# Three heads of eight lose their second mask product to GpSimd, and TensorE's first halves run two parts ahead

### What is the reference?

```python
Q = relu(x @ query_kernel + query_bias)[row]
K = relu(x @ key_kernel + key_bias)[col]
att = sum(Q.reshape(-1, 8, 16) * K.reshape(-1, 8, 16), axis=-1)
smax = segment_max(att, row)          # per node and head
sexp = exp(att - smax[row])
alpha = sexp / segment_sum(sexp, row)[row]
...
```

### Which lines change?

Heads 1, 3 and 7 have no product with the mask b any more: GpSimd subtracts the mask from the rise tile instead, in f32, between the relu and the maximum. low(n) is issued before high(n - 2). The rise tiles are three instead of two (one of them in the strided pad columns, as before), and the relu of n waits for the maximum of n - 3. The queries have one buffer instead of two, loaded in two halves of four heads; two of its heads lie in the place of the identity matrix, which GpSimd makes anew at the end of the stage. The wait ahead of the next part's masks moves from the first piece of the gap mask to the first piece of mask b.

```diff
@@ -1268,14 +1268,19 @@
         tail = m.spare[:, HH * PAIRS:HH * PAIRS + 2 * P]
         minus = tail[:, 0:P]
         mx = [tail[:, P + 64 * i:P + 64 * i + 4 * HH].bitcast(F32).rearrange("p (h k) -> p h k", h=HH) for i in range(2)]
-        q = [sb2(f"q{i}", [KS, HH, P], BF16) for i in range(2)]
+        HQ = HH // 2
+        early = sb2("q", [KS, HH - 2, P], BF16)
+        late = m.ident[0:KS, :].bitcast(BF16).rearrange("p (h n) -> p h n", h=2)
+        query = lambda h: early[:, h, :] if h < HH - 2 else late[:, h - (HH - 2), :]
         far_b = [sb2(f"far_b{i}", [P, PW], BF16) for i in range(2)]
         far_gap = [sb2(f"far_gap{i}", [P, PW], BF16) for i in range(2)]
-        rise_a = sb2("rise", [P, PW], F32)
+        rises = [sb2(f"rise{i}", [P, PW], F32) for i in range(2)]
         pads = m.at[:, :, NP:ND].bitcast(F32)
+        LOWERED = (1, 3, 7)
+        LAG = 2
         sem = lambda name: c2.enter_context(nc.semaphore("max_" + name))
-        half_scored, scored, risen, maxed, far_a_made, far_b_made, far_gap_made, ready = \
-            (sem(n) for n in "half_scored scored risen maxed far_a_made far_b_made far_gap_made ready".split())
+        half_scored, scored, risen, lowered, maxed, far_a_made, far_b_made, far_gap_made, ready, ident_clear = \
+            (sem(n) for n in "half_scored scored risen lowered maxed far_a_made far_b_made far_gap_made ready ident_clear".split())
         q_loaded = [sem(f"q_loaded{i}") for i in range(2)]
         NKG = 5
         keys_loaded = [sem(f"keys_loaded{i}") for i in range(NKG)]
@@ -1286,10 +1291,13 @@
         NALL = NR * HH
 
         def rise(n, w):
-            return rise_a[:, 0:w] if n % 2 == 0 else pads[:, 0:w // 32, :]
+            return pads[:, 0:w // 32, :] if n % 3 == 2 else rises[n % 3][:, 0:w]
 
         def shaped(n, a):
-            return a if n % 2 == 0 else a.rearrange("p (b n) -> p b n", n=32)
+            return a.rearrange("p (b n) -> p b n", n=32) if n % 3 == 2 else a
+
+        def lowered_by(n):
+            return n // HH * len(LOWERED) + sum(h <= n % HH for h in LOWERED)
 
         def width(r):
             lo, hi = PARTS[r % NPT]
@@ -1318,19 +1326,20 @@
 
         @block.sync
         def _(sp):
-            def load(b, slot):
-                if b >= 2:
-                    sp.wait_ge(scored, NPT * HH * (b - 1))
-                sp.dma_start(q[slot][:, :, :], qs[0:KS, :, b * P:(b + 1) * P]).then_inc(q_loaded[slot], 16)
+            def load(b, z):
+                if b:
+                    sp.wait_ge(scored, NPT * HH * (b - 1) + HH * (NPT - 1) + HQ * (z + 1))
+                for h, n, to in ((0, HQ, early[:, 0:HQ, :]),) if z == 0 else ((HQ, HQ - 2, early[:, HQ:, :]), (HH - 2, 2, late)):
+                    sp.dma_start(to, qs[0:KS, h:h + n, b * P:(b + 1) * P]).then_inc(q_loaded[z], 16)
 
             load(0, 0)
-            for h in range(HH):
-                load_keys(sp, 0, h)
-            load(1, 1)
-            for h in range(HH):
-                load_keys(sp, 1, h)
-            for b in range(2, SB):
-                load(b, b % 2)
+            load(0, 1)
+            for part in range(NPT):
+                for h in range(HH):
+                    load_keys(sp, part, h)
+            for b in range(1, SB):
+                load(b, 0)
+                load(b, 1)
 
         @block.tensor
         def _(pe):
@@ -1338,18 +1347,19 @@
                 return [(c, min(512, w - c)) for c in range(0, w, 512)]
 
             pe.wait_ge(ready, 1)
-            for n in range(NALL):
+            def low(n):
                 r, h = n // HH, n % HH
                 b = r // NPT
                 lo, w = width(r)
-                if r % NPT == 0 and h == 0:
-                    pe.wait_ge(q_loaded[b % 2], 16 * (b // 2 + 1))
+                if r % NPT == 0 and h % HQ == 0:
+                    z = h // HQ
+                    pe.wait_ge(q_loaded[z], 16 * (z + 1) * (b + 1))
                 if b == 0:
                     pe.wait_ge(keys_loaded[key_group(r, h)], 16 * key_loads(key_group(r, h)))
                 if n >= 2:
                     pe.wait_ge(risen, n - 1)
                 for c, k in columns(w):
-                    nc.tensor.matmul(lows[n % 2][:, c:c + k], q[b % 2][:, h, :], kk[h][:, 0, lo + c:lo + c + k],
+                    nc.tensor.matmul(lows[n % 2][:, c:c + k], query(h), kk[h][:, 0, lo + c:lo + c + k],
                                      start=True, stop=False)
                 if h == 0:
                     pe.wait_ge(far_gap_made, r + 1)
@@ -1357,15 +1367,27 @@
                     last = nc.tensor.matmul(lows[n % 2][:, c:c + k], minus, far_gap[r % 2][:, c:c + k],
                                             start=False, stop=True)
                 last.then_inc(half_scored, 1)
+
+            def high(n):
+                r, h = n // HH, n % HH
+                lo, w = width(r)
+                masked = h not in LOWERED
                 if n >= 2:
                     pe.wait_ge(maxed, n - 1)
                 for c, k in columns(w):
-                    nc.tensor.matmul(highs[n % 2][:, c:c + k], q[b % 2][:, h, :], kk[h][:, 1, lo + c:lo + c + k],
-                                     start=True, stop=False)
-                for c, k in columns(w):
-                    last = nc.tensor.matmul(highs[n % 2][:, c:c + k], minus, far_b[r % 2][:, c:c + k],
-                                            start=False, stop=True)
+                    last = nc.tensor.matmul(highs[n % 2][:, c:c + k], query(h), kk[h][:, 1, lo + c:lo + c + k],
+                                            start=True, stop=not masked)
+                if masked:
+                    for c, k in columns(w):
+                        last = nc.tensor.matmul(highs[n % 2][:, c:c + k], minus, far_b[r % 2][:, c:c + k],
+                                                start=False, stop=True)
                 last.then_inc(scored, 1)
+
+            for n in range(NALL + LAG):
+                if n < NALL:
+                    low(n)
+                if n >= LAG:
+                    high(n - LAG)
 
         @block.scalar
         def _(act):
@@ -1387,25 +1409,44 @@
                 r, h = n // HH, n % HH
                 lo, w = width(r)
                 act.wait_ge(half_scored, n + 1)
-                if n >= 2:
-                    act.wait_ge(maxed, n - 1)
+                if n >= 3:
+                    act.wait_ge(maxed, n - 2)
                 nc.scalar.activation(rise(n, w), shaped(n, lows[n % 2][:, 0:w]), ACT.Relu).then_inc(risen, 1)
                 if r + 1 < NR:
                     pieces = mask_pieces((r + 1) % NPT)
-                    if h == 0 and r:
+                    if h == len(pieces) and r:
                         act.wait_ge(scored, HH * r)
-                        act.wait_ge(far_gap_made, r)
+                        act.wait_ge(far_gap_made, r + 1)
+                        act.wait_ge(lowered, len(LOWERED) * r)
                     if h < 2 * len(pieces):
                         mask(r + 1, h // len(pieces), *pieces[h % len(pieces)])
 
         @block.gpsimd
         def _(pool):
-            for r in range(NR):
+            def gap(r):
                 lo, w = width(r)
                 pool.wait_ge(far_a_made, r + 1)
                 pool.wait_ge(far_b_made, r + 1)
                 pool.tensor_tensor(far_gap[r % 2][:, 0:w], far_gap[r % 2][:, 0:w], far_b[r % 2][:, 0:w], op=ALU.subtract)\
                     .then_inc(far_gap_made, 1)
+
+            def lower(r, h):
+                n, (lo, w) = r * HH + h, width(r)
+                pool.wait_ge(risen, n + 1)
+                pool.tensor_tensor(rise(n, w), rise(n, w), shaped(n, far_b[r % 2][:, 0:w]), op=ALU.subtract).then_inc(lowered, 1)
+
+            gap(0)
+            for r in range(NR):
+                for h in LOWERED[:-1]:
+                    lower(r, h)
+                if r + 1 < NR:
+                    gap(r + 1)
+                lower(r, LOWERED[-1])
+            pool.wait_ge(scored, NALL)
+            pool.memset(m.ident[:, :], 0.0).then_inc(ident_clear, 1)
+            pool.wait_ge(ident_clear, 1)
+            pool.affine_select(out=m.ident[:, :], in_=m.ident[:, :], compare_op=ALU.not_equal, fill=1.0,
+                               base=0, pattern=[[-1, P]], channel_multiplier=1)
             pool.wait_ge(maxed, NALL)
             pool.memset(m.at[:, :, NP:ND], 0.0)
 
@@ -1421,7 +1462,10 @@
                 r, h = n // HH, n % HH
                 b, part = r // NPT, r % NPT
                 lo, w = width(r)
-                v.wait_ge(risen, n + 1)
+                if h in LOWERED:
+                    v.wait_ge(lowered, lowered_by(n))
+                else:
+                    v.wait_ge(risen, n + 1)
                 v.wait_ge(scored, n + 1)
                 v.tensor_tensor_reduce(out=rise(n, w), in0=shaped(n, highs[n % 2][:, 0:w]), in1=rise(n, w), scale=1.0, scalar=0.0,
```

### What does the profiler show before the change?

One profiled execution on the slowest core, in us unless ns is written; L12 is line 12 of the kernel. 1 busy time (PEld: TensorE's weight loads), 2 busy tenths in 40 slices (PEclk: granted clock), 3 DMA queues, 4 the chain that ended last, 5 costly groups with the idle time before them and its releaser, 6 DMA issues. The chain is left out here.

```text
span 2241.2 us, 40382 instructions
## 1 busy us (share of the span) xinstructions
PE 1990.7 (89%) x13171; PEld 981.2 (44%) x13172; DVE 1738.4 (78%) x2459; ACT 1494.0 (67%) x2162; POOL 410.6 (18%) x489
## 2 busy tenths in 40 slices
PE   4888888998599999999989898989888887899998
PEld 3655554666355555555532222222222222355645
DVE  7999994898377777777779999999999998442222
ACT  4988985565587887888878787878788886100000
POOL 3554542111111111111110102020202021310000
PEclk9999999999799999999989999999999999899999
DMA  0000002566600000000034444444444442100000
GB/s 23 0 0 0 0 0 72 172 231 230 187 12 8 12 10 10 12 8 12 8 94 119 109 126 111 121 118 120 111 122 114 117 113 65 39 1 1 1 10 20
DMA packets 284735, 147.77 MB, mean 66 GB/s; under 512 B 182236, under 2 KB 280340, under 8 KB 284589
## 3 DMA queue, kind: packets, MB, share of 16 engines
q1 hardware_dynamic: 282919, 144.84, 23.3%
q10 hardware_dynamic: 1670, 1.01, 0.2%
HBM read 103.40 MB, written 42.38 MB: 65 GB/s over the span
## 5 line engine op out<-in xcount | busy, mean ns | idle before, releaser
L1704 DVE SCALAR_TENSOR_TENSOR counts<-counts,att_a 128x1792 f32<-128x1792 f32 x263 | 530.0, 2062 | 23.9 <-ACT counts L1674 23.9
L1674 ACT ACTIVATE counts<-ps 128x896 f32<-128x896 f32 x526 | 454.4, 915 | 98.9 <-PE ps L1591 75.6
L1591 PE MATMUL ps<-att_q,att_k 99*128 99x448 bf16 x1150 | 285.7, 363 | 22.1 <-DMA att_q<-queries 19.1
L1602 PE MATMUL ps<-counts,att_v 128*32 128x448 f32 x2104 | 256.4, 559 | 41.2 <-DVE counts L1704 15.4
L499 ACT ACTIVATE counts<-ps 128x899 f32 x261 | 246.8, 946 | 43.2 <-PE ps L446 42.7
L1426 DVE CUSTOM_DVE_ANT_1 counts<-ps,counts 128x768 f32<-128x768 f32 (+1 forms) x200 | 195.0, 975 | 77.2 <-ACT counts L1392 71.6
L1426 DVE CUSTOM_DVE_ANT_0 max_rise<-ps,max_rise 128x768 f32<-128x768 f32 (+1 forms) x200 | 194.9, 975 | 75.2 <-ACT max_rise L1392 64.9
L620 PE MATMUL ps<-counts 128*128 128x512 bf16 (+2 forms) x1050 | 203.1, 355 | 18.0 <-DVE counts L688 18.0
L1591 PEld LDWEIGHTS ps<-att_q,att_k 99*128 99x128 bf16 x1150 | 91.3, 99 | 282.4 <-ACT counts L1674 102.5
L442 PE MATMUL ps<-hot 128*128 128x192 bf16 (+1 forms) x523 | 160.4, 324 | 56.6 <-ACT hot L502 47.3
L639 ACT ACTIVATE ch_aggt<-ps 128x512 f32<-128x512 f32 (+2 forms) x21 | 11.4, 544 | 293.4 <-PE ps L620 293.4
(11 more groups left out here) (238 smaller groups left out, 3250.2 us busy)
## 6 DMA issues: line engine op xcount, KB each, us to landing
att_k<-keys SPq DMA_DIRECT2D x175, 198.0 KB
att_v<-values SPq DMA_DIRECT2D x175, 128.0 KB
counts_turned<-counts SPq DMA_DIRECT2D x25, 784.0 KB, 4.8
att_a<-counts_turned SPq DMA_DIRECT2D x175, 112.0 KB
max_q<-queries SPq DMA_DIRECT2D x25, 192.0 KB, 3.0
att_q<-queries SPq DMA_DIRECT2D x19, 173.2 KB
queries<-fl_cuts SPq DMA_DIRECT2D x24, 128.0 KB
keys<-fl_cuts SPq DMA_DIRECT2D x24, 128.0 KB
```

The source lines that it names most:

```text
L1591: last = nc.tensor.matmul(to, k[i][:, 2 * h + z, :], q[:, 2 * slot + z, :], start=True, stop=True)
L1602: last = nc.tensor.matmul(m.bank[2 * NS + d % 2][VW * z:VW * (z + 1), 0:CW], vv[d // 2 % DG][:, head, :], quad[(2 * SB * c + d) % NQ][:, z ...
L1674: nc.scalar.activation(e[n % NE][:, :, :], m.ps[:, 2 * (n % NS):2 * (n % NS) + 2, 0:CW], ACT.Exp).then_inc(exped, 1)
L1704: v.scalar_tensor_tensor(w, w, FINITE, a[i % DG][:, :].unsqueeze(1).to_broadcast([P, 4, CW]), op0=ALU.min, op1=ALU.mult).then_inc(weighed, 1)
```

### What were the times without the change?

| what | before |
|---|---|
| median of 3 runs | 2240.78 us (2239.89 to 2241.13) |
| the profiled execution: time, span | 2242.98 us, 2241.2 us |
| TensorE busy over the span | 1990.7 us, 89% |
| VectorE busy | 1738.4 us, 78% |
| ScalarE busy | 1494.0 us, 67% |
| GpSimd busy | 410.6 us, 18% |
| first and last maximum (VectorE, line 1426) | 592.9 us, 1141.6 us |

### What was expected?

TensorE was taken as the bound, then a loop through three rise tiles at 1.30 us a score: 26 us gained, less 7 us for the queries' lost buffer, leaves 19 us, so 2222 us, range 2198 to 2254.

### Did it help?

The edit hardly moved the run time (-0.41%).

The changed kernel takes 2230.9 us (2229.98 to 2232.42) against 2240.95 us of the kernel before, run beside it: 0.9959 of its time, 95% interval 0.9947 to 0.9972 (the two medians alone, divided, give 0.9955). That is 10 us faster, where 19 were forecast.

A forecast was written before the change was run, and what follows sets the result against it.

The forecast's parts named there:

- about 50 us over 400 scores: TensorE alone, one product of four gone in three heads of eight: at most 50 us come free, not all expected.
- TensorE was the bound: In the steady 480 us TensorE is busy 473 us, 1.34 us a score; ScalarE needs 1.13, VectorE 1.01.
- other waits would end last: With TensorE down to 1.22 us a score, other waits end last, so not all 50 us are expected.
- a loop through the three rise tiles: With three rise buffers the relu of head n+3 waits for the maximum of head n; costliest loop 1.29 us a score.
- (1.364 - 1.30) x 400 = 26 us: Gain over 400 scores when a score goes from 1.364 us to the loop's 1.29, taken as 1.30.
- 7 us were then taken for the queries: Charge for the queries losing their second buffer: 24 x 0.3 = 7 us.
- The 1.364 us a score: Time of a score before the change: 352 scores in the steady 480 us.
- The loop that was priced: Heads 7, 2 of the next part, 3, 6, back to 7, through GpSimd, maxima and relus: 10.3 us for eight heads.
- the subtraction put at 1.9 us: GpSimd's f32 mask subtraction over 768 or 800 elements, estimated at 1.9 us; the loop holds two.
- The 1.06 us for a maximum and the 0.5 us for a mask piece: Times entered in the loop for each of two maxima and one mask piece, cited to [rows 2].
- The way to the slower side: GpSimd's pass in the strided pad tile takes 2.5 us: 1.44 us a score, about 2270 us; slower by over 0.2%: 0.28.
- the 2.7 estimated: Half a query load may take 2.7 us to land, against about 2.4 us of other TensorE work.

### Why was the prediction half right?

**The main cause of the outcome.** The change takes a product of 0.336 us from TensorE in three heads of eight, which would give about 50 us over 400 scores, and the kernel got 10 us faster. Most of the rest is held back by the three rise tiles together with TensorE's new order. The relu of score n+3 may not start before the maximum of score n is done, and that maximum needs high(n), which stands behind low(n+2), which waits for the relu of n and, at head 0, for the late gap mask. So 16 scores take 20.6 us, where 19.6 us are to be had with TensorE 98% busy. With a fourth rise tile, the order and GpSimd's subtractions kept (and one head's keys left out for room), they took 19.7 us, the kernel 2196.78 us. GpSimd's subtraction does not hold them: without it 16 scores still took 20.6 us, and ScalarE still waited 61 us of 480 for the maximum, where it had waited 63. It is the next bound, through other buffers: with low only one part ahead, ScalarE's wait for the maximum fell to 22 us, but 16 scores took 20.7 us, because each high half then waits for the maximum two scores back to free its PSUM buffer, and the subtraction stands before that maximum. With low one part ahead and no subtraction they took 19.6 us (2200.73 us). How much of the changed kernel's chain is the order and how much the gap mask was not tried apart; nor was a fourth tile with low one part ahead.

**Right:** that TensorE was the bound and that other waits would end last once it had less to do; that a loop through the three rise tiles would be the first of them. Its size came out too, 1.29 us a score forecast and 20.6/16 = 1.29 measured, but for another loop than the one that was priced (below).

**The step that failed: (1.364 - 1.30) x 400 = 26 us**, the gain on the steady scores, from which 7 us were then taken for the queries, so that 19 were forecast. The 1.364 us a score is a mean over 480 us that holds three blocks of 23.8 to 25.5 us, in which VectorE also makes a sum of 3.4 us; they took 74.6 us together before and 74.8 us after, so nothing was gained there. An undisturbed block took 21.35 us, 1.334 us a score; with it the same step gives 14 us, and from the 17th score on the stage gained 13.4 us. The gain was worked out against a mean that was not the state in which the loop acts, and came out about twice its size.

**A term that was left out:** the start. Running two parts ahead puts the first high half behind low halves whose keys are not there yet; the first maximum comes at 597.1 instead of 592.9 us and the 17th 3.0 us later, which leaves 10.4 of the 13.4 us. With the first eight scores in the old order they came at 591.5 and 619.5 instead of 597.1 and 623.0 us, and the kernel took 2227.25 us, 0.9942 of its time before instead of 0.9959. For the 17th the order is not all: with GpSimd's subtractions left out and the order kept, it came at 618.6 us.

**Right size by luck.** The loop that was priced, 10.3 us for eight heads, runs over two of GpSimd's subtractions, two maxima, four relus and a mask piece, with the subtraction put at 1.9 us; it takes 1.64 to 1.70 us. With 1.67 us that loop would be 10.3 - 2 x 0.23 = 9.8 us for eight heads, 19.7 us for 16 scores, and it is not what holds the kernel: without any subtraction 16 scores took the same. The loop that TensorE's order makes was missed; it happened to be as long as the one that was priced. The 1.06 us for a maximum and the 0.5 us for a mask piece do not stand in the rows that were named for them, which have 0.975 us for a maximum; in the trace its accumulator is read for 0.08 us more, and a mask piece takes 0.51 to 0.80 us. The way to the slower side, a pass of 2.5 us in the strided tile, did not come: there it took 1.64 us for 768 elements.

**The queries' single buffer** was charged 7 us. Half a load lands in 2.0 us instead of the 2.7 estimated, and TensorE's matmuls waited for the second half of a load for 3 us between 620 and 1090 us (its weight loads for 13). Its own price was not measured by a run. With all eight heads masked on TensorE again, but the rest of the change kept, the kernel took 2250.11 us, 1.0052 of its time before: so the reordering, the single buffer and the late start cost some 11.5 us together, and the product, with GpSimd's pass in its place, gave back about 21.

### What carries over to other kernels?

Before work is moved off the bounding engine, count for each ring of buffers what lies between a buffer's first write and its release, and divide by the number of buffers; the ring that is longest then is the new bound. Taking one wait away can bring up another ring of the same length through other buffers, and the step then seems worth nothing: look at which waits changed, and not only at the time. An engine that runs its queue in order makes every product wait for the waits of those ahead of it, so issuing a step earlier can lengthen the chain of a later one. Take the time of a score from undisturbed blocks, not from a mean over a stage with other work in it.

### What did the runs show of the hardware?

GpSimd's two-input pass costs the same in f32 and bf16, contiguous or in strided pieces of 32: 1.64 to 1.65 us for 768 elements and 1.70 us for 800, 2.1 ns an element. The Trainium skill, GPSIMD Engine Reference, section 3.1, gives 4497 ns for an f32 add over 2048 elements, by that an estimated 2.2 ns an element; this trace agrees with its 2.1.

GpSimd was busy 302 us of 480 beside VectorE instead of 74, and the maximum, with one input in PSUM and one in SBUF, was no slower: 958 ns for 768 elements before, 957 after. The Trainium skill, GPSIMD Engine Reference, section 8, says that the two engines share their SBUF interfaces, with contention where VectorE has two SBUF inputs or a 2-port mode; no run here shows that case.

TensorE starts its products in the order of issue: the high half at 911.82 us, whose inputs were ready, did not pass the low half that waited 0.61 us for its mask. The Trainium skill, TensorE: Matmul & The Clock Gate, section The mechanism, has matmuls start and end strictly in program order; the trace agrees.
